# A graph network and a routed feed-forward layer: first tiles, a tile table, one conversion and one sum in other places, paired sums at the end, and one more gather

**Profile.** One profiled execution on the slowest core, in us unless ns is written; L12 is line 12 of the kernel. 1 busy time (PEld: TensorE's weight loads), 2 busy tenths in 40 slices (PEclk: granted clock), 3 DMA queues, 4 the chain that ended last, 5 costly groups with the idle time before them and its releaser, 6 DMA issues.

```text
span 662.9 us, 12000 instructions
## 1 busy us (share of the span) xinstructions
PE 633.2 (96%) x3703; PEld 540.9 (82%) x3703; DVE 486.0 (73%) x1303; ACT 339.5 (51%) x728; POOL 339.9 (51%) x337
## 2 busy tenths in 40 slices
PE   7999999999999999999999998999999997999993
PEld 5787887777878878877886778999998777998993
DVE  4767787897698788779768887867754686985543
ACT  4436337337534733743663287666662336673440
POOL 2212322346636646654665832371723777777773
PEclk9999999999999999999999999999999998999997
DMA  9515613211511502231171116486541145653333
GB/s 326 170 48 161 220 65 109 82 49 51 207 45 56 214 17 88 98 134 49 47 216 33 56 41 225 140 246 193 170 129 52 52 112 133 174 158 93 94 82 107
DMA packets 71690, 78.61 MB, mean 119 GB/s; under 512 B 10174, under 2 KB 57676, under 8 KB 71628
## 3 DMA queue, kind: packets, MB, share of 16 engines
q1 hardware_dynamic: 63392, 62.62, 29.9%
q0 software_dynamic: 7168, 14.69, 7.5%
q10 hardware_dynamic: 1068, 0.53, 0.3%
HBM read 56.71 MB, written 21.10 MB: 117 GB/s over the span
## 4 chain that ended last, share of the span: by engine, by line
PE 49%; POOL 18%; DVE 14%; issue 9%; ACT 5%; DMA 4%; POOLq 0%; DVEq 0%; SPq 0%
PE banks L1354 20%; POOL got L651 16%; PE banks L1347 13%; PE banks L1506 5%; PE banks L1476 5%; PE banks L1309 3%; DMA stage<-in_adj_dram 2%; PE banks L1330 2%; DVE stats L879 1%; ACT xr L710 1%; ACT rt L779 1%; PE banks L1463 1%; ACT rt L769 1%; DVE ag_lo L1093 1%; DVE rt L1125 1%
## 5 line engine op out<-in xcount | busy, mean ns | idle before, releaser
L1347 PE MATMUL banks<-A,hN_hi 128*128 128x512 f32 x384 | 153.4, 399 | 0.2
L1347 PE MATMUL banks<-A,hN_lo 128*128 128x512 f32 x384 | 150.1, 391 | 0.0
L632 POOL DMA_INDIRECT sorted_x<-xr,rows_now x112 | 117.1, 1046 | 54.0 <-issue 31.5
L651 POOL DMA_INDIRECT got<-sorted_y,slots x112 | 110.6, 987 | 55.9 <-issue 55.9
L619 POOL TENSOR_TENSOR zh<-zt,hT 128x512 f32<-128x512 f32 x42 | 54.7, 1301 | 156.3 <-ACT zt L771 156.2
L1347 PEld LDWEIGHTS banks<-A,hN_hi 128*128 128x128 f32 x384 | 72.1, 188 | 17.3 <-DVE hN_lo L1048 2.8
L757 ACT ACTIVATE ag_hi<-banks 128x512 fp32r<-128x512 f32 x48 | 28.6, 596 | 111.7 <-PE banks L1347 111.7
L1347 PEld LDWEIGHTS banks<-A,hN_lo 128*128 128x128 f32 x384 | 72.2, 188 | 14.2
L1476 PE MATMUL banks<-xT,w 128*128 128x128 f32 x512 | 63.6, 278 | 6.4 <-DVE w L1178 6.2
L1476 PEld LDWEIGHTS banks<-xT,w 128*128 128x128 f32 x512 | 60.2, 193 | 7.8 <-DVE w L1178 7.4
L1354 PE MATMUL banks<-ag_hi,wi_hi 128*128 128x512 f32 x144 | 59.1, 411 | 3.4 <-DVE ag_lo L1093 3.1
(11 more groups left out here) (183 smaller groups left out, 1264.3 us busy)
## 6 DMA issues: line engine op xcount, KB each, us to landing
stage<-in_adj_dram SPq DMA_DIRECT2D x64, 512.0 KB, 5.3
xg<-sorted_x SPq DMA_DIRECT2D x128, 64.0 KB
sorted_y<-yo SPq DMA_DIRECT2D x32, 256.0 KB
out_dram<-x SPq DMA_DIRECT2D x7, 512.0 KB, 3.3
sorted_x<-xr,rows_now POOLq DMA_INDIRECT x112
got<-sorted_y,slots POOLq DMA_INDIRECT x112
sorted_x<-zeros SPq DMA_DIRECT2D x18, 64.0 KB
w_raw<-in_L_ffn_W_dram SPq DMA_DIRECT2D x1, 1024.0 KB, 5.9
```

The source lines that it names most:

```text
L632: nc.gpsimd.indirect_dma_start(out=sorted_x[round_of(b)], out_offset=bass.IndirectOffsetOnAxis(ap=rows_now[:, t, k:k + 1].bitcast(U32), ax ...
L651: nc.gpsimd.indirect_dma_start(out=got[:, q % 2, t, j, :], out_offset=None, in_=sorted_y[r], in_offset=bass.IndirectOffsetOnAxis(ap=y_rows ...
L1347: ins = nc.tensor.matmul(AG[c], h[:, t, :], A[b % 2 if b < LAST else 0][:, t, CH * c:CH * c + CH], start=(t == 0 and h is hidden(l, hN_hi) ...
```

**Timings so far.**

| what | value |
|---|---|
| time, median of 3 runs | 665.71 us (664.22 to 666.31) |
| the profiled execution: time, span | 664.62 us, 662.9 us |
| granted TensorE clock, mean | 0.99 |
| busy: PE, PEld, DVE, ACT, POOL | 633.2, 540.9, 486.0, 339.5, 339.9 us |
| chain that ended last, by engine | PE 49%, POOL 18%, DVE 14%, issue 9%, ACT 5%, DMA 4% |
| gathers (L651) | 112, 987 ns each, 16.0% of the chain |
| adjacency conversions (L905) | 64, 747 ns each |
| four transposes of an expert tile (L1463) | 0.60 us |
| stores to `out`: 512 KB, 128 KB | 3.3 us, 2.4 us to landing |

**Reference program.**

```python
def _L0_gnn_ref(x, adj, weight, w_ih, w_hh, b_ih, b_hh):
    A = (adj != 0).astype(x.dtype)
    h = x
    for i in range(3):
        m = jnp.einsum('bnd,de->bne', h, weight[i])
        aggr = jnp.einsum('bst,bsd->btd', A, m)
        h = _gru_cell(aggr, h, w_ih, w_hh, b_ih, b_hh)
    return h

def _L0_ffn_ref(x, Wg, bg, W1, b1, W2, b2):
    gate_scores = x @ Wg + bg
    _, idx = jax.lax.top_k(gate_scores, 2)
    mask = jax.nn.one_hot(idx, 8, dtype=x.dtype).sum(axis=-2)
    h = gelu_exact(einsum('td,edh->teh', xf, W1) + b1)
    y = einsum('teh,ehd->ted', h, W2) + b2
    return einsum('ted,te->td', y, mask)

x = x + _L0_gnn_ref(_layernorm(x), adj, ...)
x = x + _L0_ffn_ref(_layernorm(x), ...)
```

**Patch.**

- `converts(b, 7)`, the conversion of the next graph's last adjacency tile, moves from the beginning of layer 2's gate work to the end of layer 2, behind `gates(b - 1)`.
- The two first operations of `first_tiles` become `tile_counts`. For table 0 they run in graph 6, layer 0, chunk 0; the rest stays at the end of that layer. For table 1 nothing moves.
- In graphs 6 and 7, layer 2, the first piece of an expert stretch goes earlier: on VectorE the copy of the first tile's weights from chunk 1 to the end of chunk 0, on TensorE the first tile's transposes from behind to before chunk 1's `from_ag`.
- Graph 1's sum moves from graph 7's layer 2 to steps 23 and 24 of stretch 1, graph 2's from steps 26 and 27 to 27 and 28.
- Graph 6, the last gathered one, is summed and stored in four pieces of two tiles, each with a semaphore of its own, behind units 12, 14, 15 and 15. Before, it was two halves behind unit 15 and one store.
- One gather into a tile that nothing reads (`unread`) is issued behind the last scatter; the first gathers wait for it too.

```diff
--- before.py
+++ after.py
@@ -246,6 +246,7 @@
         row_less = mem.over("row_less", [P, most_rows, E - 1], BF16, "beats")
         row_in = mem.over("row_in", [P, most_rows], F32, "beats", most_rows * (E - 1) * 2)
         row_gone = mem.over("row_gone", [P, most_rows], F32, "beats", most_rows * (E - 1) * 2 + most_rows * 4)
+        unread = sb("unread", [P, P])
 
         spark = sb("spark", [1, 4])
 
@@ -372,6 +373,10 @@
         yo_made = sem("yo_made")
         y_stored = [sem(f"y_stored{i}") for i in range(2)]
         got_in = [sem(f"got_in{i}") for i in range(2)]
+        pair_in = [sem(f"pair_in{i}") for i in range(T // 2)]
+        pair_step = sem("pair_step")
+        unread_in = sem("unread_in")
+        pair_summed = sem("pair_summed")
         sum_step = sem("sum_step")
         summed = sem("summed")
         out_stored = [sem(f"out_stored{i}") for i in range(2)]
@@ -437,8 +442,10 @@
         RESULT_ROWS_AT = {0: 14, 1: 18}
         PADS_AT = {1: {17: (0, 1), 18: (2, 3), 19: (4, 5), 20: (6, 7)}}
 
-        SUMS_AT = {0: ("G", 1), 1: ("G", 2), 2: ("F", FIRST_TILE[1] + 4), 3: ("D", 0),
-                   4: ("D", 5), 5: ("D", 11), 6: ("D", 15)}
+        SUMS_AT = {0: ("G", 1), 1: ("F", FIRST_TILE[1] + 1), 2: ("F", FIRST_TILE[1] + 5), 3: ("D", 0),
+                   4: ("D", 5), 5: ("D", 11)}
+
+        LAST_SUMS_AT = (12, 14, 15, 15)
         CONVERT_AT = (4, 5, 6, 7, 8, 10, 11, 13)
 
 
@@ -513,6 +520,11 @@
             def store(q):
                 sp.wait_ge(summed, 2 * q + 2)
                 sp.dma_start(out.rearrange("b (t p) d -> b p t d", p=P)[q, :, :, :], x2_tile(q, 0, T)).then_inc(out_stored[q % 2], 16)
+
+            def store_pair(i):
+                q = LAST - 1
+                sp.wait_ge(pair_summed, i + 1)
+                sp.dma_start(out.rearrange("b (t p) d -> b p t d", p=P)[q, :, 2 * i:2 * i + 2, :], x2_tile(q, 2 * i, 2)).then_inc(late_stored, 16)
 
             sp.dma_start(w_raw, weight.rearrange("i d e -> d i e")).then_inc(w_loaded, 16)
             sp.dma_start(wih_raw, w_ih.rearrange("(i j) e -> j i e", j=P)).then_inc(w_loaded, 16)
@@ -564,17 +576,20 @@
                 for q in [k for k, v in SUMS_AT.items() if v[0] == "F" and v[1] == n - 2 or v == ("G", n - FIRST_TILE[1] + 4)]:
                     store(q)
             for c in range(2):
-                for q in range(LAST):
-                    if SUMS_AT[q][0] == "D" and SUMS_AT[q][1] // E == c and q < LAST - 1:
+                for q in range(LAST - 1):
+                    if SUMS_AT[q][0] == "D" and SUMS_AT[q][1] // E == c:
                         store(q)
+                if c == 1:
+                    store_pair(0)
                 for t in range(0, CT, 2):
                     sp.wait_ge(d_added, CT * E * (c + 1) - CT + t + 2)
                     sp.dma_start(out.rearrange("b (t p) d -> b p t d", p=P)[LAST, :, CT * c + t:CT * c + t + 2, :],
                                  x2[:, T * LAST + CT * c + t:T * LAST + CT * c + t + 2, :]).then_inc(late_stored, 16)
-            store(LAST - 1)
+            for i in range(1, T // 2):
+                store_pair(i)
             for p in range(2):
-                sp.wait_ge(out_stored[p], 16 * ((LAST + 1 - p) // 2))
-            sp.wait_ge(late_stored, 64)
+                sp.wait_ge(out_stored[p], 16 * ((LAST - p) // 2))
+            sp.wait_ge(late_stored, 128)
 
         @block.gpsimd
         def _(pool):
@@ -643,6 +658,7 @@
                     pool.sem_inc(passed_by["pool"], 1)
                 if q == 0 and first == 0:
                     pool.wait_ge(a_made, 8 * B)
+                    pool.wait_ge(unread_in, 16)
                 need(pool, summed, 2 * (q - 1))
                 pool.sem_inc(passed_by["pool"], 1)
                 for t in range(first, end):
@@ -650,7 +666,8 @@
                         at = W * q + TOP * t + j
                         nc.gpsimd.indirect_dma_start(
                             out=got[:, q % 2, t, j, :], out_offset=None, in_=sorted_y[r],
-                            in_offset=bass.IndirectOffsetOnAxis(ap=y_rows[:, at:at + 1].bitcast(U32), axis=0)).then_inc(got_in[q % 2], 16)
+                            in_offset=bass.IndirectOffsetOnAxis(ap=y_rows[:, at:at + 1].bitcast(U32), axis=0)
+                        ).then_inc(pair_in[t // 2] if q == LAST - 1 else got_in[q % 2], 16)
 
             def graph(b):
                 for l in range(LAYERS):
@@ -692,6 +709,9 @@
             scale(LAST - 1)
             scatter(LAST - 2, 0, T)
             scatter(LAST - 1, 0, T)
+
+            nc.gpsimd.indirect_dma_start(out=unread[:, :], out_offset=None, in_=x.rearrange("b n d -> (b n) d"),
+                                         in_offset=bass.IndirectOffsetOnAxis(ap=zeros[:, 0, 0:1].bitcast(U32), axis=0)).then_inc(unread_in, 16)
             for q in range(3):
                 gather(q, 0, T)
             scale(LAST)
@@ -993,12 +1013,16 @@
                 ins.then_inc(tab, 1)
                 dve.wait_ge(tab, tabs[0])
 
-            def first_tiles(r):
+            def tile_counts(r):
                 z = scratch[r]
                 count = counts[:, FIRST_GRAPH[r + 1] - 1, :]
                 then(nc.vector.tensor_tensor(z.over[:, :, :], count.rearrange("p (e o) -> p e o", o=1).to_broadcast([P, E, KT]),
                                              full[:, :].rearrange("p (o k) -> p o k", o=1).to_broadcast([P, E, KT]), ALU.is_gt))
                 then(nc.vector.tensor_reduce(z.tiles_of[:, :], z.over[:, :, :], AX, ALU.add))
+
+            def first_tiles(r):
+                z = scratch[r]
+                count = counts[:, FIRST_GRAPH[r + 1] - 1, :]
                 mine = z.tiles_of[:, :].rearrange("p (o j) -> p o j", o=1).to_broadcast([P, E, E])
                 then(nc.vector.tensor_tensor(z.lower[:, :, :], before[:, :, :], mine, ALU.mult))
                 then(nc.vector.tensor_reduce(z.begins[:, :], z.lower[:, :, :], AX, ALU.add))
@@ -1067,6 +1091,15 @@
                 dve.wait_ge(sum_step, 2 * q + h + 1)
                 nc.vector.tensor_tensor(x2_tile(q, CT * h, CT), x2_tile(q, CT * h, CT), got[:, p, t, 0, :], ALU.add).then_inc(summed, 1)
 
+            def total_of_pair(i):
+                q = LAST - 1
+                p = q % 2
+                t = slice(2 * i, 2 * i + 2)
+                dve.wait_ge(pair_in[i], 16 * 2 * TOP)
+                nc.vector.tensor_tensor(got[:, p, t, 0, :], got[:, p, t, 0, :], got[:, p, t, 1, :], ALU.add).then_inc(pair_step, 1)
+                dve.wait_ge(pair_step, i + 1)
+                nc.vector.tensor_tensor(x2_tile(q, 2 * i, 2), x2_tile(q, 2 * i, 2), got[:, p, t, 0, :], ALU.add).then_inc(pair_summed, 1)
+
             def totals(kind, at):
                 for q in sorted(SUMS_AT):
                     for h in range(2):
@@ -1094,8 +1127,6 @@
                     if l == 0 and 1 <= b < LAST:
                         for c in range(2):
                             residual(b - 1, c, TR[c])
-                    if l == 2:
-                        converts(b, 7)
                     for c in range(2):
                         n = chunk_no(b, l, c)
                         dve.wait_ge(r_done, n + 1)
@@ -1116,10 +1147,10 @@
                             node_major_lo(b, l, 0)
                         if l == 2 and more:
                             input_turned_lo(b + 1, c)
-                        if l == 2 and c == 1 and b in HEAD:
-                            step(HEAD[b], STRETCH[HEAD[b]][0] - 2)
                         if l == 0 and c == 0:
                             converts(b, 0)
+                            if b == LAST - 1:
+                                tile_counts(0)
                         dve.wait_ge(n_done, n + 1)
                         dve.wait_ge(z_done, n + 1)
                         nc.vector.scalar_tensor_tensor(out=rt[c][:, :], in0=zt[c][:, :], scalar=1.0, in1=rt[c][:, :],
@@ -1136,6 +1167,7 @@
                         if l == 2 and c == 0:
                             if b in HEAD:
                                 expert[STRETCH[HEAD[b]][0]] = experts_of(STRETCH[HEAD[b]][0])
+                                step(HEAD[b], STRETCH[HEAD[b]][0] - 2)
                     if l < 2:
                         node_major_lo(b, l, 1)
                     if l == 0 and 1 <= b < LAST:
@@ -1148,6 +1180,8 @@
                         table_rows(0)
                     if l == 2 and 1 <= b < LAST - 1:
                         gates(b - 1, TR[0])
+                    if l == 2:
+                        converts(b, 7)
                     if b == LAST:
                         totals("G", l)
 
@@ -1209,6 +1243,7 @@
                         nc.vector.tensor_tensor(xd_lo[:, c, :], xrT[:, c, :], f32(xd_hi[:, c, :]), ALU.subtract).then_inc(late_lo, 1)
                 for r in TABLES_AT:
                     if s == 0 and n == TABLES_AT[r]:
+                        tile_counts(r)
                         first_tiles(r)
                         table_rows(r)
```

(6 more changed lines are left out.)

**Predicted.** It took a serial path through TensorE as the bound until the first gather, then POOL's gathers from 504.80 us. Start +2.4, idle gather -1.9, stall +2.4 and end -2.8 sum to +0.1: 665.8 us, within 661.8 to 669.3.

**Effect.**

| what | before | after |
|---|---|---|
| time, median of 4 runs each | 666.01 us (664.22 to 666.51) | 672.08 us (671.97 to 673.54) |
| the profiled execution: time, span | 664.62, 662.9 us | 672.07, 670.3 us |
| granted TensorE clock, mean | 0.99 | 0.99 |

The account below looks back on a forecast made before the run.

Parts of the forecast that it names:

- The conversion: Tile 7's conversion, moved from layer 2 to just behind the gates, costs 0.6 us in each of graphs 1 to 5: +3.0.
- The table's counts: The two table counts leave the path of graph 6, where the reduction alone took 0.49 us: -1.0 us.
- The transposes: The step's transposes now precede graph 6's last GRU products on TensorE: +0.4 us.
- The idle gather: On POOL, it takes the gap behind the first real gather, 2.20 us against 0.30 elsewhere: -1.9 us.
- The stall for graph 1's sum: Graph 3's gathers wait for this sum, ending near 574.3 us, POOL ready about 571.9: +2.4; rival, no stall: 663.4 us.
- the second expert stretch: Moving graph 1's sum brings TensorE's second stretch forward by about 2.3 us, since it waited for weight copies behind that sum.
- POOL's earlier readiness: At graph 3's gathers POOL would be ready at about 571.9 us, before graph 1's sum ends.
- The end: Two half-size operations replace four, and a 128 KB store lands in 2.4 us instead of 3.3: -2.8 us altogether.

**Why the prediction was wrong.**

The prediction was no change, 665.8 us within 661.8 to 669.3; the kernel takes 672.08, ratio 1.0103 (1.0086 to 1.0120). The main cause is the conversion of tile 7 behind the gates of graphs 1 to 5: moved alone it made the kernel before 1.0060 times as long (1.0038 to 1.0082, 4.0 us), and put back in the kernel after it left 1.0052 of the 1.0103, so by the times it carries 3.4 to 4.0 of the 6.1 us between the medians, and by the traces 3.6. The prediction named this cost, somewhat too small, and set savings against it, none of which came. That is where it failed: of three savings, 1.0 + 1.9 + 2.8 = 5.7 us, none was there, and two were losses. A stall of 2.4 us that it charged did not come either; without this luck the forecast would have been further off.

- **The conversion, +3.0 predicted (five times 0.6), 3.6 measured.** Right mechanism, size a sixth too small. At the start of graphs 2 to 6 VectorE goes from the gates through moments and row numbers to `ag_lo`, the low half of the aggregated rows, without slack, and TensorE's next products wait for it. The conversion itself is 0.69 to 0.86 us and holds the front of that stretch for 0.61 to 0.78. The stretch from the end of the gates to these products took 5.26 to 5.28 us before and 5.87 to 6.05 with the conversion moved alone, 3.6 us more over five starts, and the same in the kernel after; with the conversion put back it was 5.26 to 5.27 again. The shift of graph 6 against graph 1, 4.24 us with the conversion moved alone and 3.52 in the kernel after, says the same within the drift of -0.1 to +1.4 us that kernels without this move show. TensorE also waits 2.2 us in all for the converted tile itself, inside these 3.6 us; in its old place the tile was ready long before its use. The prediction had not named that wait.
- **The table's counts, -1.0 predicted, about +1.1 measured.** Moved alone they made the kernel 1.0017 times as long (1.0005 to 1.0030). The step that failed is that work taken from a critical place and put into a place with slack costs nothing there. In graph 6's layer 0 the counts (0.97 us) push VectorE's product `rt`, 0.69 us before, into POOL's multiplication `zh`, and overlapping it takes 2.44 us. The time gained at the layer's end is lost again in layer 1, where VectorE's `rt` takes 1.57 us instead of 1.10 and its subtraction `hT_lo`, now begun just behind POOL's next `zh`, takes 1.72 instead of 0.69. The idle time before `rt` (0.79 us) was shorter than what was put into it. In the trace graph 6's layers 0 and 1 lose 0.48 and 0.49 us.
- **The transposes, +0.4 predicted.** Right: 0.37 us more between graph 6's last layer and graph 7 with only the steps and sums moved.
- **The idle gather, -1.9 predicted, +0.8 measured.** The gap behind the first gather did shrink from 2.20 to 0.30 us. But the first gather then began 3.74 us after the last results had landed, where it had been 1.01. To the second gather it is 5.0 us instead of 4.2. The prediction took the gap as set-up that could be paid ahead for nothing; the gap went, but a longer wait ahead of the first gather came in its place. With the idle gather taken out the gap was back and the gathers stood 0.8 us earlier against graph 7. By the times, the kernel without it had the ratio 1.0081 (1.0057 to 1.0105), not told apart from 1.0103, so the 0.8 is the trace's figure.
- **The stall for graph 1's sum, +2.4 predicted, 0 measured.** The gathers of graph 3 need the sum of graph 1, and the prediction set the sum's end at 574.3 us and POOL's readiness at 571.9. (Its own terms, 571.2 + 2.7 and the 0.1 between its shifts of +2.4 and -2.3, give 574.0.) With the steps and sums moved alone the sum ended at 573.22 and POOL's gather began at 574.24, 0.52 us behind its own previous work; in the kernel after, at 576.72 and 579.44. Two things failed in it. With the shift of the whole kernel at graph 7 taken off (2.99 and 6.83 us; the prediction's was 2.4), the sum ended at 570.2 and 569.9 and not at 571.9, since the second expert stretch came forward by 3.4 us and not 2.3 (a result `yo` of it began at 563.26 - 2.99 = 560.27 us instead of 563.66, with the steps and sums moved alone). And POOL's earlier readiness was the idle gather's gain, which did not come. The times say the same: with the steps and sums moved alone the ratio is 1.0001 (0.9988 to 1.0015).
- **The end, -2.8 predicted, 0 measured.** The smaller sums and stores came as computed: the stores were confirmed at 658.6 instead of 661.2 us with the last sums and stores in four pieces and nothing else changed. But they do not end the program. POOL's DRAIN ended at 662.6 us before, 10.1 us after the start of the last gather, and at 663.1 with the four pieces alone, where the ratio is 0.9999 (0.9981 to 1.0017). The prediction read the last store as the end because it was the last thing that moved data; the record of the engines' closing instructions, with POOL's of 24.4 us, was in the trace of before.

The sum by the runs: conversion +3.6, counts +1.1, transposes +0.4 at most, idle gather +0.8, stall 0, end 0, so 5.9, where the medians lie 6.1 apart and the ratio gives 6.9 (5.7 to 8.0). The profiled pair lies 7.4 us apart, of which 1.4 arose ahead of the first changed instruction, with the granted clock at the start, and 6.0 behind it.

Left open: graph 7's start in the kernel after is 0.75 us further behind than graph 6's last layer, of which the transposes are 0.4. In the trace of after the transposes of the last expert tile between graphs 6 and 7 follow right behind a load of sorted rows (`xg`, 2.99 us, landed at 495.82); the chain of waits of before has no such load there, and no kernel here isolates it. What the drift in graphs 1 to 5 comes from, beyond the loads of adjacency tiles, is open too.

**What to carry to other kernels.**

Before moving work into idle time, see that the idle time is longer than the work and which other engine's operation comes right behind it: 1 us of VectorE work put into 0.79 us of idle time stretched its neighbour from 0.69 to 2.44 us. Work added to a serial stretch that repeats at each graph costs about its full duration each time: 0.73 us at each of five starts for a conversion of 0.69 to 0.86. Before shortening the last sums and stores, look at which engine's closing instruction ends the program: if it is another engine's drain, time taken off the last sums and stores is worth nothing while they already end ahead of it.

**What the runs showed of the hardware.**

- **VectorE and POOL on SBUF.** The same 128x512 product of VectorE took 0.69 us by itself and 2.44 us over POOL's 1.30 us multiplication; `hT_lo` took 0.69 and 1.72. The Trainium skill, SBUF — State Buffer, section "Who interferes with whom", says that VectorE's second pair of ports is GpSimd's only one and is held exclusively, the loser waiting. The trace agrees that the two contend. The stretched operations, `rt` and `hT_lo`, have both inputs in SBUF; VectorE's operations of the same size that read one input from `banks`, which TensorE writes, overlapped `zh` more than 200 times in the traces of before, of before with the counts moved alone and of after, and always took 0.69 to 0.75 us. Overlap alone is not enough either: in before `hT_lo` began 0.37 us ahead of `zh` and took 0.69, and it was `zh` that took 1.47 instead of 1.30. Which of the two holds the port is not settled by the rows: VectorE's `rt` begins first (363.55 against 364.13) and is still the one that is stretched, and spans on POOL are rough.
- **POOL's drain.** It began long before the last gather (638.2 us against 652.47 in before) and ended 10.1 to 10.4 us after the start of the last gather in all eight traces, whatever the stores did.
- **The first indirect gather.** The first gather of the kernel, with POOL idle for 20 us ahead of it, was followed by a gap of 2.20 us; with an idle gather 23 us ahead of it the gap was 0.30, but the wait ahead of it was 3.48 us instead of 0.79. Whether the gap belongs to the first gather or to the pause, and what the 2.20 us are, was not isolated.
- **The clock at the start.** The first 20 us are the same instructions in all kernels, but the granted clock fell to 0.50 (its lower level, 1.2 GHz) for different times: from about 14.2 to 17.6 us in before, 13.6 to 20.5 in after, and not at all in after with the conversion put back. TensorE had been idle from 11.7 to 13.4 us in before and from 10.1 to 13.3 in after ahead of the fall; with the conversion put back it was idle from 11.6 to 13.3, nearly as in before, and no fall followed, so the idle time alone does not explain it. At the first aggregated result (`ag_hi`, at 24 us) the seven other traces lie -0.37 to +1.93 us from before, more than several of the terms above; so shifts are to be taken from a later instruction onwards, not from the span. TensorE by windows in before, then in after (window, us, busy, granted clock, DMA share, GB/s):

```profile
14.00:15.00 1.00, 0.94 (x5) 0.59 1.04 414
...
17.00:18.00 1.00, 1.00 (x5) 0.71 1.14 280
```

```profile
14.00:15.00 1.00, 1.00 (x5) 0.50 1.01 401
...
20.00:21.00 1.00, 1.00 (x5) 0.76 0.85 229
```
